# A generator's 32 small TensorE calls become 16 back-to-back pairs, and the swiglu's two products share one pair of PSUM banks

### Which function is being tuned?

```python
# layer 1, second half
x = x + f_alpha * (silu(h @ gate_w.T) * (h @ hidden_w.T) @ out_w.T + out_b)   # 256 -> 1024 -> 256
# layer 2: weights of its own for every batch, from the condition vector
dWd = ((h_lang @ Wdd.T + bdd) * 0.1).reshape(B, 128, 256)
dWu = ((h_lang @ Wdu.T + bdu) * 0.1).reshape(B, 256, 128)
down = relu(einsum('bld,bnd->bln', x, Wd + dWd) + bd)
x = x + einsum('bln,bdn->bld', down, Wu + dWu) + bu
```

### What was edited?

Two calls are issued back to back, 16 times instead of 32. The first call of a pair goes to banks 4 and 7 as before, the second to banks 2 and 3. To free these, the hidden products of all chunks but the first five of the first tile use banks 0 and 1 alone, so the gate product of a chunk waits for the silu of the chunk before, and its hidden product for the multiply of the chunk before. In every two tiles the pairs stand behind chunks 1, 4, 7 of one and 2, 5 of the other; the first stands behind chunk 6 of the first tile, the last behind chunk 6 of the seventh. The queue now loads `hyper` for both calls, stores both slots of the pair before, and then fills both slots of `made` with the base. VectorE makes the four additions of a pair in a row.

```diff
-        def calls(s):
+        def pairs(s):
             t = s.at(1)
             if not isinstance(t, int):
-                return {f: (s.turns, (12 if s.slot(1, 2) else 7) + i) for i, f in enumerate((0, 2, 4, 5, 7))}
-            first, chunks = {0: (0, (5, 6)), 1: (2, (0, 2, 4, 5, 7)), 6: (27, (0, 2, 4, 5, 7)), 7: (32, ())}[t]
+                return {f: (s.turns, (6 if s.slot(1, 2) else 3) + i) for i, f in enumerate((2, 5) if s.slot(1, 2) else (1, 4, 7))}
+            first, chunks = {0: (0, (6,)), 1: (1, (2, 6)), 6: (13, (0, 3, 6)), 7: (16, ())}[t]
             return {f: (0, first + i) for i, f in enumerate(chunks)}
...
+        def gen_ps(k):
+            return (bank[2], bank[3]) if k else (bank[4], bank[7])
+
+        def chunk_bank(s, f, i):
+            return bank[2 * (f % 2) + i if s.first_tile(1) and f < 5 else i]
...
             def body(s):
                 if s.live(0):
-                    k = s.slot(0, 2)
-                    wait(sp, S["gen_done"], s.at(1))
-                    sp.dma_start(hyper[:, k].rearrange("p h n -> p (h n)"),
-                                 io["gen_t"][:, bass.ds(s.at(0) * 2 * GEN_N, 2 * GEN_N)]).then_inc(hyper_loaded[k], 16)
-                    wait(sp, made_stored[k], 32 * (s.turn(0, 2) - 1))
-                    for half in range(2):
-                        sp.dma_start(made[B * half:B * (half + 1), k].rearrange("p q n -> p (q n)"),
-                                     base_w[half:half + 1, bass.ds(s.at(0) * 2 * GEN_N, 2 * GEN_N)].to_broadcast([B, 2 * GEN_N])).then_inc(
-                                         base_copied[k], 16)
+                    pair = s.at(0)
+                    wait(sp, S["gen_done"], 2 * pair)
+                    for k in range(2):
+                        sp.dma_start(hyper[:, k].rearrange("p h n -> p (h n)"),
+                                     io["gen_t"][:, bass.ds((2 * pair + k) * 2 * GEN_N, 2 * GEN_N)]).then_inc(hyper_loaded[k], 16)
                 if s.live(1):
-                    k = s.slot(1, 2)
-                    sp.wait_ge(S["gen_copied"], s.at(1) + 1)
-                    for half in range(2):
-                        sp.dma_start(adapter_w[:, bass.ds(half * P // 2 * GEN_N + s.at(1) * 2 * GEN_N, 2 * GEN_N)],
-                                     made[B * half:B * (half + 1), k].rearrange("p q n -> p (q n)")).then_inc(made_stored[k], 16)
+                    pair = s.at(1)
+                    for k in range(2):
+                        sp.wait_ge(S["gen_copied"], 2 * pair + k + 1)
+                        for half in range(2):
+                            sp.dma_start(adapter_w[:, bass.ds(half * P // 2 * GEN_N + (2 * pair + k) * 2 * GEN_N, 2 * GEN_N)],
+                                         made[B * half:B * (half + 1), k].rearrange("p q n -> p (q n)")).then_inc(made_stored[k], 16)
+                if s.live(0):
+                    pair = s.at(0)
+                    for k in range(2):
+                        wait(sp, made_stored[k], 32 * pair)
+                        for half in range(2):
+                            sp.dma_start(made[B * half:B * (half + 1), k].rearrange("p q n -> p (q n)"),
+                                         base_w[half:half + 1, bass.ds((2 * pair + k) * 2 * GEN_N, 2 * GEN_N)].to_broadcast([B, 2 * GEN_N])).then_inc(
+                                             base_copied[k], 16)
...
-                wait(pe, S["g_done"], u - 1 if s.live(2) or f >= 2 else 0)
+                doubled = s.first_tile(1) and f < 5
+                if doubled:
+                    wait(pe, S["g_done"], u - 1 if f >= 2 else 0)
                 for i in both:
+                    if not doubled:
+                        pe.wait_ge(S["g_done" if i else "silu_done"], u)
...
-                            last = nc.tensor.matmul(bank[2 * (f % 2) + i][:, :], w1[a][:, at:at + P], hs[b][k][:, d, :],
+                            last = nc.tensor.matmul(chunk_bank(s, f, i)[:, :], w1[a][:, at:at + P], hs[b][k][:, d, :],
...
             def generate(s, f):
...
-                pe.wait_ge(hyper_loaded[k], 16 * uses_before(turn, first) + 16)
-                wait(pe, S["gen_copied"], call_number(turn, first))
+                for k in range(2):
+                    pe.wait_ge(hyper_loaded[k], 16 * pair + 16)
+                wait(pe, S["gen_copied"], 2 * pair)
                 hold(pe, S["passed"])
-                for chunk, ps in enumerate((bank[4], bank[7])):
-                    rows = slice(C * chunk, C * (chunk + 1))
-                    for half in range(2):
-                        last = nc.tensor.matmul(ps[B * half:B * (half + 1), :], scaled[rows, :],
-                                                hyper[rows, k, half, :], start=True, stop=True)
-                last.then_inc(S["gen_done"], 1)
+                for k in range(2):
+                    for chunk, ps in enumerate(gen_ps(k)):
+                        rows = slice(C * chunk, C * (chunk + 1))
+                        for half in range(2):
+                            last = nc.tensor.matmul(ps[B * half:B * (half + 1), :], scaled[rows, :],
+                                                    hyper[rows, k, half, :], start=True, stop=True)
+                    last.then_inc(S["gen_done"], 1)
...
-                        for chunk, ps in enumerate((bank[4], bank[7])):
-                            ins = nc.vector.tensor_tensor(made[:, k, chunk, :], made[:, k, chunk, :], ps[:, :], ALU.add)
-                        ins.then_inc(S["gen_copied"], 1)
+                        for k in range(2):
+                            ve.wait_ge(S["gen_done"], 2 * pair + k + 1)
+                            ve.wait_ge(base_copied[k], 32 * pair + 32)
+                            for chunk, ps in enumerate(gen_ps(k)):
+                                ins = nc.vector.tensor_tensor(made[:, k, chunk, :], made[:, k, chunk, :], ps[:, :], ALU.add)
+                            ins.then_inc(S["gen_copied"], 1)
```

More of the change, by code:

```diff
@@ L863, in output_ps, with pair_number @@
             return bank[7 if s.last(4) else 4 if s.last(3) else 0]
-        def calls(s):
+        def pairs(s):
             t = s.at(1)
             if not isinstance(t, int):
-                return {f: (s.turns, (12 if s.slot(1, 2) else 7) + i) for i, f in enumerate((0, 2, 4, 5, 7))}
-            first, chunks = {0: (0, (5, 6)), 1: (2, (0, 2, 4, 5, 7)), 6: (27, (0, 2, 4, 5, 7)), 7: (32, ())}[t]
+                return {f: (s.turns, (6 if s.slot(1, 2) else 3) + i) for i, f in enumerate((2, 5) if s.slot(1, 2) else (1, 4, 7))}
+            first, chunks = {0: (0, (6,)), 1: (1, (2, 6)), 6: (13, (0, 3, 6)), 7: (16, ())}[t]
             return {f: (0, first + i) for i, f in enumerate(chunks)}
[L873 to L877, removed]
+        def pair_number(turn, first):
+            return 5 * turn + first
+        def gen_ps(k):
+            return (bank[2], bank[3]) if k else (bank[4], bank[7])
+        def chunk_bank(s, f, i):
+            return bank[2 * (f % 2) + i if s.first_tile(1) and f < 5 else i]
         @block.sync
@@ L907, in _ @@
             sp.wait_ge(A["s_ready"], NA * UNITS)
             sp.wait_ge(A["pt_ready"], NA * PAIRS)
-            pipeline(sp, GEN_CALLS, 1, 2, body)
+            pipeline(sp, GEN_CALLS // 2, 1, 2, body)
             for k in range(2):
@@ L1218, in generate @@
             def generate(s, f):
-                if not s.live(1) or f not in calls(s):
+                if not s.live(1) or f not in pairs(s):
                     return
-                turn, first = calls(s)[f]
-                k = first % 2
-                if f == 5 and s.first_tile(1):
+                pair = pair_number(*pairs(s)[f])
+                if f == 6 and s.first_tile(1):
                     pe.wait_ge(A["ot_done"], NA)
@@ L1397, in gate @@
                 wait(act, S["g_done"], u - 1 if s.live(2) or f >= 2 else 0)
-                nc.scalar.activation(silu[:, f % 2, :], bank[2 * (f % 2)][:, :], ACT.Silu).then_inc(S["silu_done"], 1)
+                nc.scalar.activation(silu[:, f % 2, :], chunk_bank(s, f, 0)[:, :], ACT.Silu).then_inc(S["silu_done"], 1)
             def gated_high(s, f):
@@ L1563, in gated @@
                 wait(ve, S["g_ready"], u - 1 if s.live(2) or f >= 2 else 0)
-                nc.vector.tensor_tensor(g[:, f % 2, :], bank[2 * (f % 2) + 1][:, :], silu[:, f % 2, :],
+                nc.vector.tensor_tensor(g[:, f % 2, :], chunk_bank(s, f, 1)[:, :], silu[:, f % 2, :],
                                         ALU.mult).then_inc(S["g_done"], 1)
@@ L1608, in swiglu_body @@
                         scaled_mlp(s)
[L1609 to L1613, removed]
-                        for chunk, ps in enumerate((bank[4], bank[7])):
-                            ins = nc.vector.tensor_tensor(made[:, k, chunk, :], made[:, k, chunk, :], ps[:, :], ALU.add)
-                        ins.then_inc(S["gen_copied"], 1)
+                    if s.live(1) and f in pairs(s):
+                        pair = pair_number(*pairs(s)[f])
```

(2 more changed lines are left out.)

### What does the profiler show before the change?

The page is one execution under the profiler, slowest core; times in us unless marked ns, Lnnn a source line. Parts: engine busy times, 40 slices in busy tenths (PEclk is TensorE's granted clock), DMA queues, the critical chain, the costliest instruction groups (busy, mean ns, idle before and its releaser), DMA issues.

```text
span 761.8 us, 18779 instructions
## 1 busy us (share of the span) xinstructions
PE 742.9 (98%) x6756; PEld 601.7 (79%) x6756; DVE 527.5 (69%) x769; ACT 357.2 (47%) x693; POOL 428.6 (56%) x417
## 2 busy tenths in 40 slices
PE   8999999999999899999999999999999999999994
PEld 7888888888888799999987766767676767687883
DVE  3977777777789888998875654546565656443567
ACT  4444344444458688888764233323232422223454
POOL 4756556564777998999987424242423232100576
PEclk9999999999999999999999999999999999999998
DMA  8955444444432100000004668677686767578663
GB/s 247 282 105 105 105 114 102 102 103 116 117 77 51 46 3 3 2 0 0 3 3 125 180 180 236 178 235 194 185 240 180 224 203 204 156 273 314 201 223 125
DMA packets 80810, 105.57 MB, mean 139 GB/s; under 512 B 39760, under 2 KB 53296, under 8 KB 80624
## 3 DMA queue, kind: packets, MB, share of 16 engines
q1 hardware_dynamic: 79600, 103.19, 47.6%
q10 hardware_dynamic: 1152, 1.59, 0.7%
HBM read 75.09 MB, written 21.26 MB: 126 GB/s over the span
## 4 chain that ended last, share of the span: by engine, by line
PE 89%; DVE 4%; POOL 3%; issue 2%; ACT 0%; DVEq 0%; POOLq 0%; ACTq 0%
PE banks L434 23%; PE banks L1184 22%; PE banks L1214 12%; PE banks L1034 4%; PE banks L1234 4%; PE banks L451 4%; PE banks L1111 3%; PE banks L1069 3%; PE banks L1152 3%; PE banks L1093 2%; PE banks L1127 2%; PE banks L1837 2%; PE banks L1827 2%; PE banks L1816 1%; PE banks L471 1%
## 5 line engine op out<-in xcount | busy, mean ns | idle before, releaser
L1564 DVE TENSOR_TENSOR g<-banks,silu 128x512 f32<-128x512 f32 x64 | 44.2, 690 | 84.6 <-PE banks L1184 43.6
L1568 DVE TENSOR_TENSOR g_lo<-g,g_hi 128x512 fp32r<-128x512 f32 x64 | 59.1, 923 | 47.6 <-ACT g_hi L1404 47.6
L1398 ACT ACTIVATE silu<-banks 128x512 f32<-128x512 f32 x64 | 38.2, 597 | 106.8 <-PE banks L1184 106.8
L1404 ACT ACTIVATE g_hi<-g 128x512 fp32r<-128x512 f32 x64 | 40.4, 632 | 94.5 <-DVE g L1564 93.5
L434 PE MATMUL banks<-up_hi,xs_hi 128*128 128x512 f32 x256 | 81.8, 401 | 2.6 <-POOL xs_lo L363 2.6
L434 PE MATMUL banks<-up_hi,xs_lo 128*128 128x512 f32 x256 | 79.2, 391 | 0.0
L1184 PE MATMUL banks<-mlp_in_hi,w_hi 128*128 128x512 f32 x252 | 79.2, 395 | 0.0
L434 PE MATMUL banks<-up_lo,xs_hi 128*128 128x512 f32 x256 | 79.1, 390 | 0.0
L1184 PE MATMUL banks<-mlp_in_lo,w_hi 128*128 128x512 f32 x252 | 78.7, 393 | 0.0
L1184 PE MATMUL banks<-mlp_in_hi,w_lo 128*128 128x512 f32 x252 | 78.6, 393 | 0.0
L658 DVE SCALAR_TENSOR_TENSOR h<-banks,rstd,gelu 128x512 f32<-128x512 f32 x64 | 47.9, 748 | 35.8 <-ACT gelu L551 35.7
(11 more groups left out here) (213 smaller groups left out, 1830.0 us busy)
## 6 DMA issues: line engine op xcount, KB each, us to landing
gen_hyper<-in_gen_t SPq DMA_DIRECT2D x32, 512.0 KB, 4.7
gen_made<-base_w SPq DMA_DIRECT2D x64, 256.0 KB, 4.0
adapter_w<-gen_made SPq DMA_DIRECT2D x64, 256.0 KB, 3.2
tokens<-in_x_tok SPq DMA_DIRECT2D x32, 128.0 KB, 2.3
w_stage<-in_w_t SPq DMA_DIRECT2D x32, 128.0 KB, 2.4
tokens_again<-in_x_tok SPq DMA_DIRECT2D x32, 128.0 KB, 2.3
weight_slot<-adapter_w SPq DMA_DIRECT2D x4, 1024.0 KB, 8.9
x_sb<-in_x_t SPq DMA_DIRECT2D x7, 512.0 KB, 6.2
```

Of the source, the lines that this page charges most:

```text
L1398: nc.scalar.activation(silu[:, f % 2, :], bank[2 * (f % 2)][:, :], ACT.Silu).then_inc(S["silu_done"], 1)
L1404: nc.scalar.activation(gs[0][:, f % 2, :], g[:, f % 2, :], ACT.Copy).then_inc(S["g_hi_done"], 1)
L1564: nc.vector.tensor_tensor(g[:, f % 2, :], bank[2 * (f % 2) + 1][:, :], silu[:, f % 2, :], ALU.mult).then_inc(S["g_done"], 1)
L1568: nc.vector.tensor_tensor(gs[1][:, f % 2, :], g[:, f % 2, :], gs[0][:, f % 2, :].bitcast(FP32), ALU.subtract).then_inc(S["g_ready"], 1)
```

### How fast was the old version?

| | |
|---|---|
| median of 3 runs | 762.73 us (762.12 to 763.38) |
| profiled execution, span | 761.8 us |
| TensorE matmuls busy | 742.9 us, 98% of the span |
| weight loads busy (beside the matmuls) | 601.7 us, 79% |
| VectorE busy | 527.5 us, 69% |
| ScalarE busy | 357.2 us, 47% |
| GpSimd busy | 428.6 us, 56% |
| chain that ended last | TensorE 89%, VectorE 4%, GpSimd 3%, issue 2% |
| mean granted TensorE clock | 0.997 of full speed |

### What happened to the run time?

Run time stayed within half a per cent, down by 0.43%.

The changed kernel takes 759.72 us (759.12 to 761.03) against 763.35 us (762.12 to 764.66) for the kernel before beside it: ratio 0.9957, 95% interval 0.9946 to 0.9968, 3.6 us by the medians. The profiled execution spans 758.4 us, 3.4 us less.

A forecast was written before the change was run, and what follows sets the result against it. TensorE was taken to bound the stretch where the generator runs; halving the transitions of 32 calls saves 16 x 0.35 = 5.6 us, with banks, additions and transfers costing nothing, giving 757.2 us, range 755.5 to 760.5.

The forecast's parts named there:

- The low end of the gain, 3.0 us: TensorE's generator calls: if the second call costs the whole 1.02 us, 16 x 0.19 = 3.0 us is left.
- TensorE enters and leaves the small matmuls 16 times less: TensorE in the swiglu stretch: pairs halve the transitions, 16 x 0.35 = 5.6 us less, all on the path.
- one pair of banks costs nothing: Swiglu products: next chunk's second product starts 2.8 us after the hidden product ended; the gating multiply normally takes about 0.9 us.
- the additions fit: VectorE: a pair's four additions take 2.5 us in a row, within the 4.2 us before the next multiply.
- the doubled batch of transfers comes in time: Stores and base copies: 11.6 us with the addition against 15.5 us between pairs, some 4 us left for doubling.
- 10.3 us for the refill: Made buffers, busy stretch: time from a store's issue to the addition that needs the refilled buffer.
- a stretch by half: Strongest slower case: refill 15.5 us, cycle 1.3 us over the interval, costing 20 us, about 777 us; chance of slower 0.10.

### Why was the prediction right in its direction and its range, and too high in its gain?

Forecast were 757.2 us, in a range of 755.5 to 760.5, from 5.6 us saved and nothing lost. The changed kernel takes 759.7 us, 3.6 us less than the kernel before by the medians and 3.4 us by the profiled spans. That this lies in the range is partly luck. The low end of the gain, 3.0 us, stood for a second call that costs 1.02 us more. It cost 0.86 us, as forecast; the missing gain went to waits that the forecast had put at nothing, and 1.05 us of gain that it did not foresee made up for a part of them.

**The main cause is as forecast: TensorE enters and leaves the small matmuls 16 times less.** The forecast split a call's 1.21 us into 0.86 us of streaming and 0.35 us of transition. In the trace a pair costs 2.08 us (1.88 us, and 0.20 us more in the six matmuls behind it), two single calls 2.42 us. With the second call of each pair moved behind the out product, and transfers, banks and the order of the additions unchanged, the kernel took 765.6 us, 0.42% over the kernel before instead of 0.43% under it, and the swiglu's stretch grew by 6.0 us, of which 16 x 0.34 = 5.4 us are the transitions. The Trainium skill, page "TensorEngine Tiling (Array Packing)", section "Key Properties", says that changing the tiling mode drains TensorE; that fits the costs at both edges of a block, 0.34 us together, and none between the two calls of a pair, where the second adds its two waves of 0.43 us and nothing else. What the first full matmuls behind a block show is the exit: steps of 0.34 us instead of 0.23.

**The step that failed is that one pair of banks costs nothing.** With the swiglu's two products always on banks 0 and 1, the gate product of a chunk (the first of the two) must wait until ScalarE has taken silu of the gate product before. The argument looked at the usual chunk, where VectorE's multiply of the two products ends about 1.8 us before its bank is needed again. In all chunks but one nothing waits, as it said. In the sixth chunk of the first tile TensorE now waits for the silu of the fifth, which is 1.2 us late. This is ScalarE at that place in the changed kernel (timeline: start us, us, idle before):

```profile
412.88 1.06 ACT L730 ACTIVATE mlp_in_hi<-mlp_in 128x1024 fp32r<-128x1024 f32 x1 [4.01 <-POOL mlp_in L720]
413.84 0.93 ACT L1434 ACTIVATE weight_slot<-weight_slot 32x16 f32<-32x16 f32 x4
414.66 0.57 ACT L1412 ACTIVATE silu<-banks 128x512 f32<-128x512 f32 x1
```

and TensorE:

```profile
413.72 0.39 PE L1227 MATMUL banks<-g_hi,w_lo 128*128 128x512 f32 x1
415.29 0.74 PE L1197 MATMUL banks<-mlp_in_hi,w_hi 128*128 128x512 f32 x2 [1.18 <-ACT silu L1412]
```

ScalarE sat 4.0 us idle for GpSimd's preparation of the next tile's input, with the silu behind it in its queue. The second pair of banks had hidden that. Put alone into the kernel before, the shared banks cost 0.25% (0.13 to 0.38) with this one wait, 1.3 us in the trace's stretch. In the changed kernel it costs 1.5 us from step to step.

**What the forecast did not look at is what a call did for its neighbours.** It took a call to be pure cost. A call behind the first chunk of a tile also gave VectorE 1.2 us before the next out product, which needs the accumulators that VectorE empties in y_alpha, behind its split of g (g_lo). VectorE in such a place, kernel before, with a call behind that chunk (the out product starts at 556.11 us):

```profile
552.11 1.79 DVE L1568 TENSOR_TENSOR g_lo<-g,g_hi 128x512 fp32r<-128x512 f32 x1 [0.70 <-ACT g_hi L1404]
553.83 1.40 DVE L1577 SCALAR_TENSOR_TENSOR y_alpha<-banks,vecs,cond_vectors 128x512 f32<-128x512 f32 x2
```

and in the changed kernel, without one (the out product was due at about 514.8 us, one step of 0.23 behind the matmul that started at 514.59):

```profile
510.98 0.69 DVE L1578 TENSOR_TENSOR g<-banks,silu 128x512 f32<-128x512 f32 x1 [0.79 <-PE banks L1197]
512.37 1.61 DVE L1582 TENSOR_TENSOR g_lo<-g,g_hi 128x512 fp32r<-128x512 f32 x1 [0.70 <-ACT g_hi L1418]
513.90 1.40 DVE L1591 SCALAR_TENSOR_TENSOR y_alpha<-banks,vecs,cond_vectors 128x512 f32<-128x512 f32 x2
515.22 0.67 DVE L1578 TENSOR_TENSOR g<-banks,silu 128x512 f32<-128x512 f32 x1
```

Before, y_alpha ended 0.9 us ahead of the out product; after, 0.5 us behind the time it was due, and the slower first step adds 0.1. That happens in three tiles, 0.63 + 0.72 + 0.71 = 2.06 us. It is not the pair's four additions: VectorE was idle for 0.8 us just before this chunk's multiply, at 510.98 us. With the pairs behind chunks 0, 3, 6 and 1, 4 instead of 1, 4, 7 and 2, 5, all three waits went, and the kernel took 757.8 us.

The missing call is only one part of it. The other is a slow g_lo, which took 1.61, 1.70 and 1.74 us in these three chunks where it usually takes 0.69. The last tile of the changed kernel has no call at all and a g_lo of usual length, and there y_alpha ends 0.5 us ahead of the out product, which starts at 670.46 us without a wait:

```profile
667.91 0.69 DVE L1582 TENSOR_TENSOR g_lo<-g,g_hi 128x512 fp32r<-128x512 f32 x1 [0.70 <-ACT g_hi L1418]
668.52 1.40 DVE L1591 SCALAR_TENSOR_TENSOR y_alpha<-banks,vecs,cond_vectors 128x512 f32<-128x512 f32 x2
```

All nine g_lo over 1.3 us in the changed kernel (of 64), and all nine in the kernel before, run while GpSimd prepares the next tile's input, and the last tile has no such work beside it. That GpSimd is what slows them was not tested.

**That the additions fit held.** TensorE never waited for them in the changed kernel. The forecast set 2.5 us of additions against 4.2 us of a chunk and left out what else VectorE does there, but a chunk with a pair lasts 6.2 us. Even the three stalls of 0.35 us that the kernel before had there are gone, a gain of 1.05 us that the forecast left out: all three were calls in the chunk right behind another call, waiting for that one's late additions, and between two pairs there are now always at least two chunks without one.

**That the doubled batch of transfers comes in time held too, but the forecast's figure was misread, and the margin was thin once.** The forecast took 10.3 us for the refill of a slot of `made` (the buffer that is stored to DRAM and then filled with the base weights again), from the stores issued at 539.12 us to the additions at 549.43 us in the kernel before. These are of different slots. The additions at 549.43 us use the slot whose stores were issued here, 15.9 us ahead of them:

```profile
533.57 1.16 SPq L905 DMA_DIRECT2D adapter_w<-gen_made  x2
```

From the issue of a slot's stores to the landing of its new base copies the kernel before took 8.9 us in the median (8.2 to 10.3), so the figure was near the right size by luck. The changed kernel took 10.4 us in the median, which is not a stretch by half, but once 14.0 us, which is. There the second two additions of a pair waited for the base copy:

```profile
508.90 1.28 DVE L1629 TENSOR_TENSOR gen_made<-gen_made,banks 128x512 f32<-128x512 f32 x2 [1.03 <-DMA gen_made<-base_w]
```

TensorE lost nothing by it: these additions ended at 510.18 us, and the next pair, which waits for them, started at 519.82.

**The account:** 5.4 us from the transitions and 1.05 us from the old stalls, less 2.06 us for y_alpha and 1.5 us for the late silu, gives 2.9 us; the traces' stretches differ by 3.3 us. The remaining 0.4 us of gain is not assigned to any row.

### What carries over to other kernels?

Small matmuls between full ones are priced in two parts: what they stream, and an entry and exit that is paid per block, 0.34 us here; only the second shrinks when blocks are joined. Before a call is moved, look at which engine used its time as slack: a chunk that lost its call here lost 0.7 us on another engine's queue, where that engine's work was slow as well. A second buffer that is idle in the usual chunk may carry one unusual one, so look for the longest delay of its reader, not the median.

### What did the runs show of the hardware?

Four 64x64 matmuls of one wave start within the same tenth of a microsecond and two calls of two waves follow one another in 1.88 us, so the second call adds 1.88 - 1.02 = 0.86 us, as one call's own two waves of 0.43 us suggest. The entry and exit cost the same whether a block stands behind a gate and hidden product or behind an out product (0.20 and 0.18 us in the work that follows). After an idle wait the next full matmuls lose another 0.1 us or so: the first step behind the waits is 0.30 to 0.34 instead of 0.23 us, so the idle figures of the waits sum to less than they cost (1.3 us against 2.06 for y_alpha). VectorE's g_lo, 128x512 and the same each time, took 0.69 us in the usual chunk and 1.4 to 2.9 us in nine of 64, each time beside GpSimd's steps for the next tile's input.
